# Sandwich attention and FFN: Wo and FFN run half by half from bf16 weight copies, x1 transposed by DMA

### What is the reference?

```python
x = x + layernorm(attn(layernorm(x), Wq, Wk_down, Wv_down, Wk_up, Wv_up) @ Wo.T)
u = layernorm(x)
gate = top2_softmax(u @ gate_W.T)                      # 28 experts
h = einsum('nd,erd->ner', u, lora_A) * (gate * 2.0)
x = x + layernorm(u @ base_W.T + einsum('ner,eor->no', h, lora_B))
```

### What was edited?

Wo and the FFN now do all eight column blocks of half 0 and then all eight of half 1 (32 passes in one loop; the PSUM banks alternate between passes). Every pass streams its own four weight pieces, so each piece is loaded twice, into four buffers, on SyncE's queue. These come from bf16 copies in DRAM, which GpSimd's queue makes from the f32 inputs right after the last K and V input is issued; the own rows, lora_A with the gate, and lora_B are copied too. x1 is no longer normalized before the FFN product: the y norm also subtracts the mean of x, the row scale 1/sd is applied to the gate's logits alone, and the FFN's layer norm takes it up in its eps (VE8). SyncE's queue transposes each x1 tile from SBUF to SBUF, in the weight stream. The gate and lora_A rows are done inside pass 13 (half 0) and pass 21 (half 1). Half 0 is finished under the passes of half 1, and the last pass goes tile by tile.

```diff
+    for n in range(32):
+        g.dma_start(out=t.WOC[n], in_=t.WO[n]).then_inc(t.woc_st[n // 4], 16)
+    for tile in range(8):
+        g.dma_start(out=t.XOC[tile], in_=t.XOWN[tile * 128:(tile + 1) * 128, :]).then_inc(t.xoc_st, 16)
...
+    for n in range(32):
+        g.dma_start(out=t.BWC[n], in_=t.BW[n]).then_inc(t.bwc_st[n // 4], 16)
...
+def pass_of(stage, half, oc):
+    return stage * 16 + half * 8 + oc
+
+
+LORA = {pass_of(0, 1, 5): 0, pass_of(1, 0, 5): 1}
...
+for _k in range(8):
+    TRANS[FIRST[pass_of(_k // 4, 1 - _k // 4, 1 + _k % 4), 3]] = _k
...
-                tp = pe.transpose(bank16(t, b)[:, c8 * 128:(c8 + 1) * 128],
-                                  t.U[tile % 2][:, c * 128:(c + 1) * 128], t.IDENT[:])
...
+    for p in range(31):
+        other = (1 - p % 2) * 4
         for c in range(32):
             if c % 8 == 0:
-                wload(piece_no(0, oc, c // 8))
+                wload(FIRST[p, c // 8])
...
+                if c == 0:
+                    evicted(p, tt)
+                mm = product(p, c, tt)
...
+            if p in LORA and c == 7:
+                others_evicted(p)
+                lora_rows(LORA[p], FIRST[p, 0] + 1, other)
+            if p in LORA and c == 26:
+                gated_rows(LORA[p], other)
+        if p >= 16:
+            for tt in range(4):
+                lora_out(p, tt)
+    for tt in range(4):
+        evicted(31, tt)
         for c in range(32):
...
+            if tt == 0 and c % 8 == 0:
+                wload(FIRST[31, c // 8])
+            product(31, c, tt)
+        lora_out(31, tt)
...
+    for n, (kind, i) in enumerate(STREAM):
+        if n >= 4:
+            freed(n - 4)
+        if kind == "WO":
+            sp.wait_ge(t.woc_st[i // 4], 64)
+            sp.dma_start(out=t.W[n % 4][:], in_=t.WOC[i]).then_inc(t.w_ld[n % 4], 16)
...
+        if n in TRANS:
+            half, tt = divmod(TRANS[n], 4)
+            sp.wait_ge(t.x1_rdy, TRANS[n] + 1)
+            sp.dma_start_transpose(ut[:, half, :, tt * 128:(tt + 1) * 128], t.Y[TRANS[n]][:]
+                                   ).then_inc(t.ut_ld[half], 16)
```

More of the change, by code:

```diff
@@ L67, in tensors @@
     t.Q = A("Q", [128, 2 * 32 * 512], BF16, O_B)
-    t.X1R = [A("X1R%d" % i, [128, 4096], BF16, O_B + i * 8 * KB) for i in range(4)]
+    t.F = t.Y[0:4] + [A("F%d" % i, [128, 4096], BF16, O_B + (i - 4) * 8 * KB) for i in range(4, 8)]
     t.WQ = [A("WQ0", [128, 4096], BF16, O_C), A("WQ1", [128, 4096], BF16, O_C + 8 * KB),
@@ L111, in tensors @@
     t.ZG = A("ZG", [128, 8], F32, O_R + 9 * KB)
-    t.HS = [A("HS%d" % i, [128, 224], BF16, O_R + 9 * KB + 64 + 448 * i) for i in range(2)]
+    t.HS = [A("HS%d" % i, [128, 224], BF16, O_R + 9 * KB + 64 + 448 * i) for i in range(4)]
+    t.MX8 = A("MX8", [128, 8], F32, O_R + 12 * KB)
+    t.R8 = A("R8", [128, 8], F32, O_R + 12 * KB + 32)
+    t.VE8 = A("VE8", [128, 8], F32, O_R + 12 * KB + 64)
     t.PS = [nc.alloc_psum_tensor("ps%d" % i, [128, 1024], F32) for i in range(4)]
@@ L166, in tensors @@
     t.fn_rdy, t.out_rdy = S("fn_rdy"), S("out_rdy")
-    t.x1_ld = [S("x1_ld%d" % i) for i in range(4)]
-    t.out_st = [S("out_st%d" % i) for i in range(6)]
+    t.x1_ld = [S("x1_ld0"), S("x1_ld1")]
+    t.outa_st = [S("outa_st0"), S("outa_st1")]
+    t.outb_st = S("outb_st")
     return t
@@ L302, with weight_stream @@
 INVERSE = inverse_steps()
[L307 to L322, removed]
+def pass_of(stage, half, oc):
+    return stage * 16 + half * 8 + oc
+LORA = {pass_of(0, 1, 5): 0, pass_of(1, 0, 5): 1}
+def weight_stream():
+    out, freed, used = [], [], 0
+    for p in range(32):
+        stage, oc = p // 16, p % 8
+        for q in range(4):
+            out.append(("WO" if stage == 0 else "BW", oc * 4 + q))
+            if stage == 0 and q == 3:
+                freed.append(("y_mm", 4 * (p + 1)))
+            else:
+                used += 1
+                freed.append(("w_mm", used))
+            if p in LORA and q == 0:
+                out += [("AG", 0), ("AG", 1)]
+                used += 1
+                freed += [("w_mm", used), ("h_mm", LORA[p] + 1)]
+    return out, freed
+STREAM, FREED = weight_stream()
+TRANS = {}
+FIRST = {}
+for _n, _e in enumerate(STREAM):
+    if _e[0] != "AG":
+        FIRST[(len(FIRST) // 4, len(FIRST) % 4)] = _n
+for _k in range(8):
+    TRANS[FIRST[pass_of(_k // 4, 1 - _k // 4, 1 + _k % 4), 3]] = _k
 SUMS = list(range(28)) + [32, 28, 33, 29, 34, 30, 35, 31]
@@ L414, in lora_b @@
[L414 to L438, removed]
+    for n in range(32):
+        g.dma_start(out=t.WOC[n], in_=t.WO[n]).then_inc(t.woc_st[n // 4], 16)
+    for tile in range(8):
+        g.dma_start(out=t.XOC[tile], in_=t.XOWN[tile * 128:(tile + 1) * 128, :]).then_inc(t.xoc_st, 16)
+    for k in range(2):
+        g.dma_start(out=t.AGC[k], in_=t.AG[k]).then_inc(t.agc_st, 16)
+    for oc in range(8):
+        g.dma_start(out=t.BMC[oc], in_=t.BM[oc]).then_inc(t.bmc_st, 16)
@@ new lines, in gpsimd_program, with residual, reload @@
+    for n in range(32):
+        g.dma_start(out=t.BWC[n], in_=t.BW[n]).then_inc(t.bwc_st[n // 4], 16)
+    g.wait_ge(t.xoc_st, 128)
+    g.wait_ge(t.z_mm, 128)
+    def residual(tile):
+        if tile > 0:
+            g.wait_ge(t.x1_rdy, tile)
+        g.dma_start(out=t.XRA[:], in_=t.XOC[tile]).then_inc(t.xa_ld, 16)
+    def reload(tile):
+        if tile < 2:
+            g.wait_ge(t.x1_rdy, 8)
+        else:
+            g.wait_ge(t.out_rdy, 2 * (tile - 1))
+        g.wait_ge(t.x1_st[tile], 16)
+        g.dma_start(out=t.X1R[tile % 2][:], in_=t.X1D[tile]).then_inc(t.x1_ld[tile % 2], 16)
@@ new lines, in store @@
+    def store(tile):
+        for hf in range(2):
+            g.wait_ge(t.out_rdy, 2 * tile + hf + 1)
+            g.dma_start(out=t.OUT[tile * 128:(tile + 1) * 128, hf * 2048:(hf + 1) * 2048],
+                        in_=t.OSTA[hf][:]).then_inc(t.outa_st[hf], 16)
+    residual(0)
+    for tile in range(4):
+        residual(tile + 1)
+        g.wait_ge(t.x1_rdy, tile + 1)
+        g.dma_start(out=t.X1D[tile], in_=t.Y[tile][:]).then_inc(t.x1_st[tile], 16)
+    for tile in range(5, 8):
+        residual(tile)
@@ L441, in tensor_program @@
+    reload(0)
+    reload(1)
+    for tile in range(4):
+        store(tile)
+        if tile < 2:
+            reload(tile + 2)
+    for hf in range(2):
+        g.wait_ge(t.outa_st[hf], 64)
 def tensor_program(nc, t):
@@ L680, in wload @@
     def wload(n):
[L681 to L703, removed]
-                tp = pe.transpose(bank16(t, b)[:, c8 * 128:(c8 + 1) * 128],
-                                  t.U[tile % 2][:, c * 128:(c + 1) * 128], t.IDENT[:])
-            tp.then_inc(t.tp_mm, 1)
@@ L708, in tensor_program, with lora_rows @@
-    for p in range(16):
-        oc, half = p // 2, p % 2
+        pe.wait_ge(t.w_ld[n % 4], 16 * (n // 4 + 1))
+    def lora_rows(half, n, b0):
+        pe.wait_ge(t.ut_ld[half], 64)
+        for k in range(2):
+            wload(n + k)
+            for tt in range(4):
+                for c in range(16):
+                    q = (half * 32 + k * 16 + c) * 512
+                    mm = pe.matmul(bank(t, b0 + tt)[:, 0:252], t.Q[:, q + tt * 128:q + (tt + 1) * 128],
+                                   t.W[(n + k) % 4][:, c * 252:(c + 1) * 252],
+                                   start=(k == 0 and c == 0), stop=(k == 1 and c == 15))
+            if k == 0:
+                mm.then_inc(t.w_mm, 1)
+        mm.then_inc(t.h_mm, 1)
@@ L710, in tensor_program, with gated_rows, evicted @@
+    def gated_rows(half, b0):
+        pe.wait_ge(t.hs_rdy, half * 4 + 4)
+        for tt in range(4):
+            pe.transpose(bank16(t, b0)[:, 512 + tt * 128:512 + (tt + 1) * 128],
+                         t.HS[tt][:, 0:128], t.IDENT[:])
+            tp = pe.transpose(bank16(t, b0 + 1)[0:96, 512 + tt * 128:512 + (tt + 1) * 128],
+                              t.HS[tt][:, 128:224], t.IDENT[:])
+        tp.then_inc(t.hst_mm, 1)
+    def evicted(p, tt):
         if p == 0:
             pe.wait_ge(t.exp_rdy, 32 * NU)
+            return
@@ L712, in tensor_program, with others_evicted, product @@
         if p == 1:
             pe.wait_ge(t.on_rdy, 64)
+            return
+        if p < 18:
+            pe.wait_ge(t.y_ev, (p - 2) * 4 + tt + 1)
+        else:
+            pe.wait_ge(t.f_ev, (p - 18) * 4 + tt + 1)
+        if p - 1 in LORA:
+            pe.wait_ge(t.hst_ev, LORA[p - 1] + 1)
+    def others_evicted(p):
+        if p <= 16:
+            pe.wait_ge(t.y_ev, 4 * p)
+        else:
+            pe.wait_ge(t.f_ev, 4 * (p - 16))
+    def product(p, c, tt):
+        half = p // 8 % 2
+        q = (half * 32 + c) * 512 + tt * 128
+        return pe.matmul(bank(t, p % 2 * 4 + tt), t.Q[:, q:q + 128],
+                         t.W[FIRST[p, c // 8] % 4][:, (c % 8) * 512:(c % 8 + 1) * 512],
+                         start=(c == 0), stop=(c == 31 and p < 16))
@@ new lines, in lora_out @@
+    def lora_out(p, tt):
+        half, b = p // 8 % 2, (p - 16) % 2
+        if tt == 0:
```

(399 more changed lines are left out.)

160 lines of the change are left out of this document (31 added, 129 removed).

### What did one profiled run look like?

The page is one execution under the profiler, slowest core; times in us unless marked ns, Lnnn a source line. Parts: engine busy times, 40 slices in busy tenths (PEclk is TensorE's granted clock), DMA queues, the critical chain, the costliest instruction groups (busy, mean ns, idle before and its releaser), DMA issues.

```text
span 2579.0 us, 36843 instructions; the slowest of 8 cores (2569.1 to 2579.0 us)
## 1 busy us (share of the span) xinstructions
PE 2372.6 (92%) x13465; PEld 1099.5 (43%) x13465; DVE 971.0 (38%) x1945; ACT 802.6 (31%) x868; POOL 103.3 (4%) x200
## 2 busy tenths in 40 slices
PE   7999999998998999999999999999984799999991
PEld 3344444443444444444444444444434354444440
DVE  0566666313324555655556610010025510001015
ACT  4100000000018888888888800000025500000023
POOL 2000000000000000000000000000000000000000
PEclk9999999999999999999999999999996799999996
DMA  9899999468910000000004055334558364444439
GB/s 154 138 138 147 146 145 161 84 107 153 164 34 1 2 2 2 2 2 1 2 1 67 2 90 89 67 66 80 85 99 167 83 103 70 70 70 70 76 102 316
DMA packets 35210, 216.27 MB, mean 84 GB/s; under 512 B 5472, under 2 KB 5472, under 8 KB 11616
## 3 DMA queue, kind: packets, MB, share of 16 engines
q0 software_dynamic: 27792, 177.19, 42.9%
q1 hardware_dynamic: 7248, 36.73, 4.3%
HBM read 365.89 MB, written 25.19 MB: 152 GB/s over the span
## 4 chain that ended last, share of the span: by engine, by line
PE 81%; ACT 5%; DMA 4%; DVE 4%; issue 3%; DVEq 2%; POOL 0%; ACTq 0%; POOLq 0%; SPq 0%
PE ps L724 16%; PE ps L502 16%; PE ps L781 15%; PE ps L597 8%; PE ps L652 7%; PE ps L565 6%; ACT P L1217 3%; PE ps L630 3%; PE ps L532 2%; DMA XT<-XTO 2%; DMA XRA<-XOWN 1%; PE ps L616 1%; DVEq L975 1%; PE ps L606 1%; DMA OUT<-OST 1%
## 5 line engine op out<-in xcount | busy, mean ns | idle before, releaser
L1217 ACT ACTIVATE P<-ps 128x1024 bf16<-128x1024 f32 (+1 forms) x576 | 524.5, 951 | 98.0 <-PE ps L597 84.9
L781 PE MATMUL ps<-W,Q 128*128 128x512 bf16 x2048 | 446.7, 380 | 0.0
L724 PE MATMUL ps<-W,Q 128*128 128x512 bf16 x2048 | 443.3, 380 | 0.0
L502 PE MATMUL ps<-XT,WQ 128*128 128x512 bf16 x1920 | 424.8, 381 | 1.2 <-DMA WQ<-WQ 1.2
L597 PE MATMUL ps<-Q,KF 128*128 128x512 bf16 (+15 forms) x1536 | 323.3, 313 | 36.2 <-ACT P L1217 23.7
L652 PE MATMUL ps<-P,VF 128*128 128x512 bf16 (+15 forms) x1536 | 322.5, 312 | 1.8 <-ACT VF L1205 1.3
L781 PEld LDWEIGHTS ps<-W,Q 128*128 128x128 bf16 x2048 | 200.6, 98 | 242.1 <-issue 2.3
L724 PEld LDWEIGHTS ps<-W,Q 128*128 128x128 bf16 x2048 | 200.6, 98 | 242.1 <-issue 1.5
L502 PEld LDWEIGHTS ps<-XT,WQ 128*128 128x128 bf16 x1920 | 183.0, 98 | 228.7 <-issue 19.4
L977 DVE RECIPROCAL RZ<-ps 128x128 f32<-128x128 f32 x256 | 245.2, 958 | 60.0 <-PE ps L665 41.4
L597 PEld LDWEIGHTS ps<-Q,KF 128*128 128x128 bf16 x1536 | 114.2, 97 | 203.1 <-issue 147.0
(11 more groups left out here) (125 smaller groups left out, 1443.9 us busy)
## 6 DMA issues: line engine op xcount, KB each, us to landing
W<-WO POOLq DMA_DIRECT2D x32, 1024.0 KB, 8.6
W<-BW POOLq DMA_DIRECT2D x32, 1024.0 KB, 10.1
WQ<-WQ POOLq DMA_DIRECT2D x30, 1024.0 KB, 10.2
XS<-XB POOLq DMA_DIRECT2D x24, 1024.0 KB, 10.6
XR<-XTB POOLq DMA_DIRECT2D x24, 1024.0 KB, 12.1
OUT<-OST SPq DMA_DIRECT2D x16, 1024.0 KB, 7.3
XT<-XTO POOLq DMA_DIRECT2D x16, 512.0 KB, 32.5
X1D<-Y SPq DMA_DIRECT2D x8, 1024.0 KB, 7.5
```

Of the source, the lines that this page charges most:

```text
L502: mm = pe.matmul(bank(t, b0 + e), t.WQ[hd % 3][:, c * 128:(c + 1) * 128], t.XT[:, c * 1024 + e * 512:c * 1024 + (e + 1) * 512], start=(c = ...
L724: mm = pe.matmul(bank(t, half * 4 + tt), t.Q[:, q + tt * 128:q + (tt + 1) * 128], w[:, (c % 8) * 512:(c % 8 + 1) * 512], start=(c == 0), s ...
L781: mm = pe.matmul(bank(t, half * 4 + tt), t.Q[:, q + tt * 128:q + (tt + 1) * 128], w[:, (c % 8) * 512:(c % 8 + 1) * 512], start=(c == 0), s ...
L1217: s.activation(t.P[n % NPR][:, 0:wid], t.PS[j % 2][:, 0:wid], AF.Exp, scale=SCALE).then_inc(t.exp_rdy, 1)
```

### How long did it take before?

| what | before |
|---|---|
| median time | 2576.89 us |
| profiled execution: time, span of the slowest core | 2580.0 us, 2579.0 us |
| spans of the 8 cores | 2569.1 to 2579.0 us |
| TensorE busy | 2372.6 us (92%) |
| VectorE, ScalarE busy | 971.0, 802.6 us |
| chain that ended last | PE 81%, ACT 5%, DMA 4%, DVE 4%, issue 3% |
| DMA queues moved | 216.27 MB, mean 84 GB/s |

### What was predicted before the run?

TensorE was taken to bound Wo and FFN: start of Wo, 32 passes and two LoRA products sum to 2431 us, plus a 22 us tail gives span 2453; predicted 2452 us, range 2436 to 2490.

### Faster or slower?

New time over old: 0.9565, so faster.

The changed kernel takes 2465.66 us (2462.27 to 2467.77, 4 runs) beside 2577.08 us for the kernel before on the same chip: the ratio is 0.9565, with a 95% interval of 0.955 to 0.958, so 111 us less.

The account below looks back on a forecast made before the run.

Parts of the forecast that it names:

- run on through both stages: Wo and FFN: norms, residuals and gating of one half run under the other half's passes; TensorE done at 2431, 95 us saved.
- leaving one tile's output for the end: After the last matmul: one tile's output remains, where before half the tokens' output was still due at about 2526.
- estimate of 22 us: Tail after TensorE: one tile's eviction, statistics and norm, two additions of 2.25 us, a store of some 8, 4 of backlog.
- backlog of 4 us: Tail after the last matmul: 4 us of work left over from the tiles before, part of the 22 us.
- Taking them off TensorE: Between Wo and FFN: the change drops the 256 PE transposes, counted among what lets TensorE run on.
- 4 MB per pass: Wo and FFN weight loads: each pass loads its own 4 MB, 152 GB/s in 27.6 us, which should fit.
- The sum: TensorE's end: 1487.3 + 16 x 27.6 (Wo) + 16 x 29.37 (FFN) + two LoRA products of at most 16.0 = 2431 us.
- three loaded weight buffers cover 21 us: Weight stream beside DMA transposes: three loaded buffers cover 21 us; only transposes far slower than plain transfers would stall TensorE.
- two LoRA products: Term of TensorE's time after attention, added to the Wo and FFN passes: at most 16.0 us each.
- The named way to end slower: DMA transposes queued ahead of weights: at 45 us each, eight stall TensorE some 190 us, about 2640 in all; slower: 0.05.

### Why was the prediction right?

**The main cause: each half's norms run under the other half's passes.** Before, between Wo and the first FFN passes, TensorE waited 64.3 us for the norms, residuals and evictions of transposes that lead to the FFN's input, and its granted clock fell as far as 0.50 of full speed (1.2 of 2.4 GHz). Most of it stands in two rows of the kernel before (us in total, times, longest):

```profile
PE ps L704 <- ACT Q L1257: 41.2, 8, 15.5
PE ps L704 <- ACT U L1236: 13.6, 2, 11.9
```

Doing all column blocks of half 0 and then those of half 1 puts that chain beside passes of the other half, 27.6 us each. The forecast that TensorE would run on through both stages held but for one wait for weights on most cores (below). The number that shows it: when TensorE was made to wait for x1 once per half, with nothing else changed, it idled 80 us and the kernel took 2538.9 us (one execution), not 2465.7, so 73 of the 111 us are this overlap, net of the weight wait that it brings. What the dropped normalization of x1 is worth by itself no run shows.

**The tail.** The forecast said that leaving one tile's output for the end shortens it. After the last matmul 15.6 us are left, not 54.8. With the last pass run for its four tiles together the kernel took 2484.2 us, so the order by tiles is worth 18.5 us. The rest of the shorter tail, some 20 us, was not tested alone; half 0's output, which was still due after the last matmul before and is now stored under half 1 (the last of its stores is issued at 2271.8 us), is the likely reason. The estimate of 22 us for this tail was high, since the last tile needs 14.7 us from eviction to end: the last stores landed in 4.1 us, where it counted some 8 us, and there was no backlog of 4 us.

**The transposes.** Taking them off TensorE was booked as part of the gain, and it is a small part. Inside the passes they would cost 14.3 us, and the kernel that did this took 2472.1 us, within the uncertainty of the 2465.7 us with the DMA queue, whose transposes cost the slowest core a wait for weights instead.

**Weight traffic.** The forecast was that 4 MB per pass fit. They do, at a DMA share of 0.43 in Wo's first half. Casting loads from f32 in place of the bf16 copies fit less well: with the DMA transposes the kernel took 2810 us, and with TensorE transposes 2502.8 us. So the halves without the copies keep some 74 of the 111 us, once the DMA transposes are gone.

**What was mis-sized.** The sum had TensorE done at 2431; it was done at 2446.5, 15.5 us later. The tail was 7 us shorter than forecast, so the total came nearer than its terms: part of the closeness of 2452 to 2465.7 is luck.
- It took the start of Wo from the kernel before, 1487.3, since the DMA queues were almost empty under attention. The copies ended in time but were not free: Wo starts at 1489.1 to 1495.5, on average at 1492.4, and before at 1486.6. Without the copies of Wo and the base weights it starts at 1486.3. The trace shows TensorE's "issue" waits in attention grow from 0.2 to 2.4 us per core to 2.6 to 7.7 us while the DMA share is 1.00; without the two copies they are 0.2 to 2.7 us again. What it waits for there, and whether that is all of the 6 us, no run shows.
- It let the eight transposes pass without a stall, because three loaded weight buffers cover 21 us. Five of the eight cores stalled once, for up to 10.3 us. On the slowest core SyncE needed 20.2 us to issue the first transpose and could send no weights meanwhile; the next piece, free to load after 6.9 us, landed 16 us after its late issue. With the lower granted clock behind the wait (0.87 over the next 16 us) this core took 11.9 us longer from the first Wo to the last FFN matmul than a core without the wait.

```profile
1743.08 20.17 SPq L1359 DMA_TRANSPOSE Q<-Y  x1
1763.40 7.62 SPq L1349 DMA_DIRECT2D W<-WOC  x4
```

- Against this, each of the two LoRA products took 13.9 us and not up to 16.0, which had been read in a stretch with a granted clock of 0.72.

The named way to end slower, transposes of some 45 us each, was a real mechanism under another load: with weights cast on the way in, they took 47 to 114 us to land on the slowest core, and that kernel (2810 us) was slower than the one before.

### What carries over to other kernels?

Where a stage needs a full row before the next can start, run one block of tokens to the end and give TensorE the other block meanwhile, even if every weight is then loaded twice: here TensorE idled 80 us when it had to wait for the chain, and the 76 MB of copies that feed the double loads cost attention 6 us. The copies are worth a run of their own: without them, and with the transposes on TensorE, the kernel was 31 us slower, part of it by the order of loads on one queue. Do the last pass tile after tile, so that one tile's epilogue and not four stands behind the last matmul. Before a transpose goes to the DMA queue, price it on TensorE at the full clock (1.79 us for 128x4096 here), and look at what else the issuing queue has to send in that time; in this kernel the two ways came out level.

### What did the runs show of the hardware?

A DMA transpose of a 1 MB tile is not like a plain transfer. With only the weight loads beside it (TensorE made to wait for x1), it keeps SyncE issuing for 7.1 us and lands in 9.2 us, where a plain weight load of 1 MB on the same queue lands in 4.8 us. The Trainium skill (Advanced Engine Details and Errata, section X-Bar Transpose (TRN2)) says that transposing DMAs are as fast as regular ones; by these landings that does not hold here, for a transpose from SBUF to SBUF beside a load from DRAM.

Its issue stretches with what is on the other queue: up to 26 us beside plain residual loads and x1 stores from GpSimd's queue, up to 92 us beside casting weight loads. Around the first of the latter the DMA share was 1.16 at 108 GB/s, against 0.85 at 152 GB/s for the casting loads alone, earlier in the same execution.

The f32 to bf16 copies from DRAM to DRAM moved 110 GB/s at a DMA share of 1.00, below the 147 GB/s at a share of 0.98 of casting loads into SBUF (200 to 400 us, both kernels).
